# Two transformer layers on one core: the second attention's value products, the router's last operations and the pause in the capacity search are rescheduled

### Which function is being tuned?

```python
x = x + attn0(layernorm(x))            # 16 heads of 8, differential
x = x + moe0(layernorm(x))             # top 2 of 8 experts, each with a capacity
x = x + attn1(layernorm(x))
x = x + moe1(layernorm(x))             # top 4 of 8 experts, weights normalised, plus a shared expert

# moe0: capacity = ceil(1.25 * 4096 * 2 / 8) = 1280; an expert keeps its 1280 heaviest tokens
sort_order = weight_order[grouped_order]
slot = jnp.arange(A) - offsets[se]
keep = slot < capacity

# attn1: 16 heads of 64, causal
scores = jnp.where(mask[None, None, :, :], jnp.einsum('biph,biqh->biqp', K, Q), NEG_INF)
attn = jax.nn.softmax(scores / np.sqrt(d_head), axis=-1)
z = jnp.einsum('biph,biqp->biqh', V, attn)
out = jnp.einsum('bqf,df->bqd', z_flat, W_O)

# moe1's router
top_k_weights = take_along_axis(softmax(logits), top_k_indices)
top_k_weights = top_k_weights / (top_k_weights.sum(-1, keepdims=True) + 1e-20)
```

### What does the change do?

In the capacity search one more step of the side work lies between `try` and `spread`. In the second attention all four `values` products of a pair are issued in the odd round, where before blocks 0 and 1 were in the odd round and 2 and 3 in the even round after it. `op1` moves from round 3 to 2, `rturn1` from 8 to 7, `logits` from 10 to 9, three of the eight `v1` products from rounds 6, 7, 9 to 6, 8, 10. `weigh1` (five small VectorE operations that normalise the router's weights) moves from the end of round 13 to the end of round 1 of the next batch.

```diff
@@ capacity()
         for bit in BITS:
             add("try", bit)
             yield
+            yield
             add("spread", bit)
             yield
             add("hit", bit)
@@ beside(k, b)
-        if k == 3 and b > 0:
+        if k == 2 and b > 0:
             add("op1", b - 1)
         if k == 5 and b + 1 < NB:
             add("turn1", b + 1)
-        if k == 8 and b > 0:
+        if k == 7 and b > 0:
             add("rturn1", b - 1)
-        if k == 10 and b > 0:
+        if k == 9 and b > 0:
             add("logits", "d", b - 1)
@@ after_round(k, b)
             elif k == 12:
                 add("chosen", "d", b - 1)
-            elif k == 13:
-                add("weigh1", b - 1)
+        if k == 1 and b > 1:
+            add("weigh1", b - 2)
 
     def last_route():
+        add("weigh1", NB - 2)
         add("op1", NB - 1)
@@
-    V1_AT = (6, 7, 9, 11, 12, 13, 14, 15)
+    V1_AT = (6, 8, 10, 11, 12, 13, 14, 15)
@@
-            add("values", z, 2 * ((x - 3) % 2))
-            add("values", z, 2 * ((x - 3) % 2) + 1)
+        if x % 2 and 0 <= z < NU // 4:
+            for kb in range(4):
+                add("values", z, kb)
```

More of the change, by code:

```diff
@@ L460, in schedule @@
             add("norm", u + 1)
-        if 0 <= z < NU // 4:
-            add("values", z, 2 * ((x - 3) % 2))
-            add("values", z, 2 * ((x - 3) % 2) + 1)
+        if x % 2 and 0 <= z < NU // 4:
+            for kb in range(4):
+                add("values", z, kb)
         if x < 2:
```

### Where does the old version spend its time?

How to read it: one execution, slowest core, us unless ns; L and a number is a source line. 1 busy time by engine, 2 the same in 40 slices (tenths; PEclk the granted TensorE clock), 3 DMA queues, 4 the chain that set the end, 5 groups by cost and what they waited for, 6 DMA issues and landing times.

```text
span 1740.1 us, 27706 instructions
## 1 busy us (share of the span) xinstructions
PE 1611.9 (93%) x9447; PEld 962.8 (55%) x9447; DVE 1162.0 (67%) x3621; ACT 949.4 (55%) x2422; POOL 750.1 (43%) x1237
## 2 busy tenths in 40 slices
PE   4689989998998899997999999999999999999998
PEld 2334333333335788887446555565656565656776
DVE  5579889987963367734766767767676767673322
ACT  2467767776773233333565656656565656564443
POOL 6113443344345655554553635444454543342221
PEclk7599999999998999999999999999999999999999
DMA  5445645563414465575000000000000000000000
GB/s 130 115 96 98 119 113 102 99 120 102 99 65 137 142 210 173 173 223 163 13 13 1 13 2 10 5 7 7 3 12 1 13 1 1 1 1 1 19 13 19
DMA packets 65984, 114.53 MB, mean 66 GB/s; under 512 B 13114, under 2 KB 32444, under 8 KB 65836
## 3 DMA queue, kind: packets, MB, share of 16 engines
q0 software_dynamic: 28608, 71.28, 18.2%
q1 hardware_dynamic: 36800, 40.69, 7.2%
q10 hardware_dynamic: 436, 0.79, 0.1%
HBM read 73.05 MB, written 39.78 MB: 65 GB/s over the span
## 4 chain that ended last, share of the span: by engine, by line
PE 68%; DVE 17%; ACT 5%; issue 4%; POOL 3%; DMA 2%; another core or an unknown queue 0%; ACTq 0%; POOLq 0%; DVEq 0%
PE pS L1109 8%; PE bank L1139 8%; PE bank L1122 7%; PE bank L1095 7%; DVE mx L1511 6%; PE bank L961 4%; PE bank L1148 3%; PE pS L1036 3%; PE pS L1037 3%; PE bank L1088 3%; PE pS L931 3%; PE bank L1199 2%; PE bank L1051 2%; ACT ar L1347 2%; PE bank L890 2%
## 5 line engine op out<-in xcount | busy, mean ns | idle before, releaser
L2074 POOL TENSOR_SCALAR ar<-ar,rd 128x512 f32<-128x512 f32 (+3 forms) x512 | 264.7, 536 | 384.7 <-DVE rd L1808 384.6
L1347 ACT ACTIVATE ar<-ar,nm 128x512 f32<-128x512 f32 (+3 forms) x512 | 285.6, 558 | 200.9 <-DVE nm L1799 200.6
L1511 DVE TENSOR_REDUCE mx<-pS 128x1 f32<-128x512 f32 x512 | 320.1, 681 | 58.3 <-PE pS L931 50.5
L1799 DVE CUSTOM_DVE_ANT_0 ar<-pS,maskf 128x512 f32<-128x512 f32 (+3 forms) x512 | 228.4, 483 | 29.8 <-PE pS L1109 28.3
L1272 ACT ACTIVATE ar<-bank 128x512 f32<-128x512 f32 x342 | 193.7, 595 | 98.2 <-PE bank L952 92.4
L931 PE MATMUL pS<-ar1r 64*128 64x512 f32 x512 | 211.6, 489 | 29.4 <-DVE mx L1511 21.4
L1122 PEld LDWEIGHTS bank<-identf,ar 128*128 128x128 f32 x1280 | 151.5, 141 | 119.6 <-issue 104.2
L1122 PE MATMUL bank<-identf,ar 128*128 128x128 f32 x1280 | 186.7, 275 | 6.5 <-ACT ar L1357 4.1
L931 PEld LDWEIGHTS pS<-ar1r 64*128 64x128 f32 x512 | 91.8, 196 | 176.4 <-DVE mx L1511 156.5
L1109 PE MATMUL pS<-ar 64*128 64x512 f32 (+3 forms) x1024 | 173.8, 458 | 0.0
L1139 PE MATMUL bank<-ar 128*64 128x512 f32 (+3 forms) x1024 | 167.1, 448 | 0.6 <-DVE ar L1815 0.6
(11 more groups left out here) (254 smaller groups left out, 2841.8 us busy)
## 6 DMA issues: line engine op xcount, KB each, us to landing
rows_in<-zrow SPq DMA_DIRECT2D x16, 1024.0 KB, 4.8
ar1r<-dk POOLq DMA_DIRECT2D x28, 256.0 KB, 8.4
dk<-xT SPq DMA_DIRECT2D x21, 256.0 KB
rows_out<-ar SPq DMA_DIRECT2D x35, 128.0 KB
dq<-xT SPq DMA_DIRECT2D x16, 256.0 KB
ar1r<-dq POOLq DMA_DIRECT2D x14, 288.0 KB, 6.3
ar1r<-dq POOLq DMA_DIRECT2D x14, 256.0 KB, 5.6
x<-in_x SPq DMA_DIRECT2D x8, 256.0 KB, 4.2
```

Of the source, the lines that this page charges most:

```text
L1347: S.activation(p, p, ACT.Exp, bias=nm1[:, c:c + 1], scale=-1.0, accum_out=den1[:, c:c + 1]).then_inc(*s_e1.inc(u, a))
L1511: V.tensor_reduce(mx[Gr % 2][:, col:col + 1], bS[n % 3], AX.X, ALU.max, negate=True).then_inc(*s_mx.inc(Gr, c))
L1799: V.tensor_tensor_reduce(pr_[pi][:, 0:w], pS[u % 2][:, 512 * a:512 * a + w], maskf[:, 512 - w:512], -0.125, 3e38, ALU.add, ALU.min, accum_ ...
L2074: G.tensor_scalar(p, p, rd1[:, c + a:c + a + 1], 1.0, ALU.mult, ALU.mult).then_inc(*s_p1.inc(u, a))
```

### How long did it take before?

| what | value |
|---|---|
| time, median of 3 (lowest to highest) | 1739.07 us (1735.05 to 1742.06) |
| the profiled execution: time / span | 1741.31 us / 1740.1 us |
| PE (TensorE matmul) busy | 1611.9 us, 93% |
| PEld (weight load) busy | 962.8 us, 55% |
| DVE (VectorE) busy | 1162.0 us, 67% |
| ACT (ScalarE) busy | 949.4 us, 55% |
| POOL (GpSimd) busy | 750.1 us, 43% |
| chain that ended last | PE 68%, DVE 17%, ACT 5%, issue 4%, POOL 3%, DMA 2% |
| costliest lines in that chain | L1109 8%, L1139 8%, L1122 7%, L1095 7% (PE), L1511 6% (DVE) |

### What happened to the run time?

Run time stayed within half a per cent, up by 0.48%.

The changed kernel takes 1744.65 us (median of 20 runs), the kernel before 1737.62 us (median of 20 runs beside them); the ratio is 1.0048 with a 95% interval of 1.0030 to 1.0066. It is slower by about half a per cent. (The ratios here are those of the record, with their intervals; the quotient of the two medians can differ a little, 1.0040 here.) The profiled execution after has a span of 1751.3 us against 1740.1 us.

What follows compares the result with a forecast made beforehand. TensorE was taken to bound the second attention. Gains of 16 us (10 joining, 3 copy wait, 3 search) against 12 us of losses gave -4 us: 1735 us, expected range 1721 to 1748 us.

Steps and rivals of the forecast that it cites:

- TensorE bounds the second attention: Second attention: TensorE busy 98.82 of 100 us, VectorE 72.27; only shorter TensorE work or fewer TensorE waits can pay.
- Joining 64 blocks to others: Second attention's value products: 0.23 us fixed cost a block, at most 15 us gained, 10 us counted.
- Some 24 even rounds have nothing else to fill them: Second attention: second transposes wait for VectorE's copy of the first, 0.5 us a round, 12 us lost.
- Even rounds that hold other work: Second attention: no loss counted for these; the 12 us covered only some 24 rounds where nothing else fills in.
- Moving the gate operations: Second attention: TensorE's 6.8 us wait in six waits for the copy of projected heads shrinks; 3 us gained.
- The pause in the search: Capacity search: the wait for the counts, 3.0 us in 12 waits, goes; 3 us gained.
- The other side: Second attention: 24 bare rounds wait 0.9 us each (22 us), joining gives 5 us: 1750 us; slower by over 0.5%: 0.21.

### Why was the prediction wrong?

The forecast was 1735 us, 4 us less than the 1739.07 us of then, as the balance of 16 us of gains and 12 us of losses. The kernel became slower: 1744.65 us against 1737.62 us, ratio 1.0048 (1.0030 to 1.0066). **The main cause is the joining of the value products. With them split again, the output projection, which has to move with them, back in its round, and all else of the change kept, the kernel took 1729.61 us against 1739.12 us for the kernel before beside it (ratio 0.9927, 0.9903 to 0.9952), and the second attention 740.6 us, against 757.7 us with them joined. That is 17.1 us of loss, because even rounds lost the TensorE work that covered the copies out of PSUM by ScalarE and VectorE.** Against it stand 5.2 us gained in the stage by the moves and about 4.9 us by the longer pause: 17.1 - 5.2 - 4.9 = 7.0 us. That this meets the measured 7 us so closely is luck: two executions of the same order of the second attention, before and with the longer pause alone, differ by 0.9 us, and the interval of the pause's gain is 1.9 to 7.8 us.

- *TensorE bounds the second attention, and only its work and waits count.* Right. VectorE was busy for 72 of 100 us before and after; TensorE's listed waits in the stage rose from 13.5 to 28.2 us, and the stage by 11.9 us.
- *Joining 64 blocks to others takes a fixed cost away from each: 0.23 us by the line through two block lengths, 15 us in all, of which 10 us were counted because the ends are modelled.* Right. From the start of a block to the start of what follows, the two blocks take 0.80 + 1.65 us and the joined one 2.30 us: 0.15 us each, 9.6 us for 64. The 0.23 us was too large because it came from shown durations (0.87, 1.72 and 2.38 us), whose modelled ends reach 0.07 us into what follows. The Trainium skill says in "Perfetto Trace Analysis", section "Identifying the Most-Contended Engine", that matmul busy time does not tell how close TensorE is to its limit, since its instructions are pipelined; this trace agrees so far that the busy time of the value products fell by 15.1 us and the stage took 11.9 us more. It says in "TensorE: Matmul & The Clock Gate", section "Step-by-step: what each phase is for", that the drain of one matmul overlaps the filling of the next; the 0.07 us by which a block's shown end passes the next start agree with it.
- *Some 24 even rounds have nothing else to fill them (called bare here), and the second transposes wait there about 0.5 us for the copies of the first: 12 us.* Right. Twenty such rounds lost a value block, and their transposes with the waits behind them took 13.3 us more, 0.56 us in a typical one: first for ScalarE's copy (0.33 us), then for VectorE's. With the value products split again only there, the second attention took 7.2 us less than with the whole change and the kernel was level with before (ratio 1.0002, 0.9984 to 1.0021); 3 us of the difference to 13.3 us are the 20 joins that this undoes.
- *Even rounds that hold other work were put at nothing.* **This is the step that failed.** The forecast counted losses only where nothing else fills the even round, and gave no reason why the others should be free. The 42 others lost 15.9 us, more than the bare ones. Their other work, the values' projection in 35 of them and the output projection in seven, writes the one bank that VectorE empties of the heads' projection, and the value block had stood before it. With the block there, the values' projection started 3.79 us into the round, mostly 0.36 to 0.66 us behind the end of VectorE's copy; without it, it is ready sooner and starts 0.05 to 0.06 us behind that end in all 35 rounds. The lost time is 0.2 to 0.8 us a round; where it was 0.2 us, the idle part was 0.13 us, under the 0.15 us from which waits are listed. That it lies in these rounds is borne out by an experiment: with only the bare rounds split again, 750.5 - 740.6 = 9.9 us of the 17.1 us stay. Its share by rounds and its cause in this bank are read from the starts in the traces and were not tested by a run of their own.
- So for the joining the forecast had -10 + 12 = 2 us, and the runs showed -12.4 (the 9.3 us of 62 joins, and waits that had stood in the blocks) + 13.3 + 15.9 + 0.2 = 17.0 us.
- *Moving the gate operations (five small VectorE operations on the router's weights) away saves 3 us of a 6.8 us wait.* Right in kind; with the products split, round 14 fell by 0.96 us in five batches, 4.8 us, and the stage by 5.2 us. In the full change its wait is only partly gone (3.8 us of 5.9), because the value block that stood before it is gone as well. Of the six waits five stood there, in batches 1 to 5, and the sixth in the first batch, so it was not one a batch.
- *The pause in the search saves 3 us.* The pause alone gave 1734.0 us for 1739.12 us, ratio 0.9972 (0.9955 to 0.9989), about 4.9 us. Two sizes were missed that partly cancel: a pass with a search round took 6.16 us and one without 5.46 us, so there was more to win than the 3.0 us of waits that one window of one engine listed (23 passes fell by 9.2 us), and the end of the search gave 5.5 us back, where VectorE's last bookkeeping kept TensorE waiting up to 3.25 us in the short passes.
- The other side had been drawn at 1750 us, for bare rounds that wait the full 0.9 us and a join that gives only 5 us. Neither happened: they lost 0.56 us and the join gave its 10 us. The measured time lies between the forecast and that figure for a reason that was not on the list.

### What carries over to other kernels?

Before moving TensorE work from one round to another, ask what it stood in front of: a block between two users of a PSUM bank covers the copy that empties the bank, even if the trace shows no wait there. Ask it in every round that loses such a block, also where other work follows: here those rounds lost 15.9 us, the empty ones 13.3 us. Take the cost of a block from its start to the start of what follows it, not from its shown duration. A round length that stays the same does not show that nothing was saved (11.42 and 11.47 us here): a wait too short for the list of waits can have taken it, and the tell is a start that follows the end of a copy at the same distance in every round. Where a gap is to be filled, fill it with work that does not itself need the engine that the gap waits for: the heads' projection in the gap took 0.37 us off one round and put 0.35 us on the next, the value products took the wait away.

### What was not expected of the hardware?

TensorE's groups take less of its time than their rows show: 0.80 us for 0.87, 1.65 for 1.72, 2.30 for 2.38 us, so the shown durations of the value products fell by 15.1 us where joining saved some 10 us. The values' projection follows the end of VectorE's copy by 0.05 to 0.06 us in all 35 even rounds of the changed kernel. The rounds also repeat to about 0.01 us between executions of the same order (rounds 0 and 1 of a batch: 4.38 and 5.23 us in three kernels, on different occasions), while the experts' stage, with its transfers, took 288.1 and 282.9 us in two executions of the same instructions; a difference of 3 us is visible in the former in one trace and needs repeated timing in the latter. The exception in the former is the first batch, whose round 11 took 10.16 and 8.75 us in two executions of the same order.
